# Where VectorE's side work stands in a fused adaLN block: a list paced by a model, evictions taken back from ScalarE, constants multiplied in the opening

## The edit

Side work is no longer bound to steps written by hand: side_lists orders it by head, step_times and side_steps place it by assumed costs and by the evictions that are due, and every engine reads the places from AT. The sums of wmod reach from head 0 to head 9 (before: 0 to 10, with ten of them in head 2), and the units M 3, M 4 and M 5 stand in heads 4, 6 and 10 instead of 2, 3 and 14. The last layer norm of tiles 0 to 3 is done in heads 11 to 13, from rows read back from DRAM, and h2 has two buffers. VALUES is empty: VectorE evicts all of K and V. The addition of beta to x is an accumulating DMA and no longer an operation of GpSimd, and its operand BETGA is F32. In head 0 the V units 1 and 2 are exchanged. Eleven matmuls of constants (awake) are put into the opening. GATED is 11 instead of 12, and the expert unit of tile 11 comes later among the jobs. The O units still add the row bo + bv wo by one matmul each.

```diff
     if h == 0:
-        u += [("V", 0, 1), ("V", 0, 2), ("V", 0, 3), ("Q", 0, 2), ("Q", 0, 3)]
+        u += [("V", 0, 2), ("V", 0, 1), ("V", 0, 3), ("Q", 0, 2), ("Q", 0, 3)]
         u += [("T", 1, 0), ("T", 1, 1)] + [("Q", 1, j) for j in range(4)]
     elif h == 1:
...
     elif g <= LAST:
         if h % 2 == 0:
             u += [("Q", g, j) for j in range(4)] + [("K", g, 0), ("K", g, 1)]
-            if h == 2:
-                u += [("M", 3, 0), ("M", 3, 1)]
+            if h == 4:
+                u = [("M", 3, 0), ("M", 3, 1)] + u
+            if h == 6:
+                u = [("M", 4, 0), ("M", 4, 1)] + u
+            if h == 10:
+                u += [("M", 5, 0), ("M", 5, 1)]
         else:
             u += [("K", g, 2), ("K", g, 3)] + [("V", g, j) for j in range(4)]
-            if h == 3:
-                u += [("M", 4, 0), ("M", 4, 1)]
     if h == 14:
-        u += [("G", 0, 0), ("M", 5, 0), ("M", 5, 1), ("O", 13, 0), ("O", 13, 1)]
+        u += [("G", 0, 0), ("O", 13, 0), ("O", 13, 1)]
     if h in EARLY:
         u += [("E", t, j) for t in EARLY[h] for j in range(2)]
...
-SUMS = ([(0, s) for s in (13, 15, 17, 27, 29, 31)] + [(1, s) for s in (4, 6, 26, 28, 30)]
-        + [(2, s) for s in (2, 7, 9, 11, 13, 18, 20, 22, 26, 28)] + [(3, s) for s in (7, 9, 13)]
-        + [(4, 17), (4, 24)] + [(h, 24) for h in range(5, 11)])
+UNIT_US = {"T": 0.44, "C": 0.44, "Q": 1.74, "K": 1.74, "V": 1.73, "O": 1.73, "B": 1.73, "M": 1.05,
+           "R": 0.22, "E": 1.73, "G": 2.5}
+
...
+def step_times():
+
+    blocks = [1.15] * BLOCKS * NT
+    for k in range(len(FIRST), len(ORDER)):
+        u = ORDER[k]
+        first = ENDS[k - 1] + 1 if k > len(FIRST) else 0
+        for m in range(first, ENDS[k] + 1):
+            blocks[m] += UNIT_US[u[0]] / (ENDS[k] + 1 - first)
+    clock = [0.0]
+    for n in range(NSTEP + 8):
+        clock.append(clock[-1] + max(1.95, blocks[min(n // 2, BLOCKS * NT - 1)]) / 2)
+    return clock
...
+DEFERRED = 4
+TURNS = list(range(DEFERRED, 10)) + [0, 1, 10, 2, 3, 11] + list(range(12, NT))
+
+
+def side_lists():
+
+    side = {h: [] for h in range(NT)}
+    side[1] = [("stat", 4), ("stat", 5), ("centre", 4), ("scale", 4), ("clamp", 0), ("spread", 0),
+               ("centre", 5), ("scale", 5), ("clamp", 1), ("spread", 1), ("sum", 24), ("sum", 25)]
+    side[2] = [("pre_stat", 0), ("sum", 26), ("pre_centre", 0), ("pre_scale", 0), ("sum", 27),
+               ("sum", 28), ("stat", 6), ("stat", 7), ("sum", 29)]
+    side[3] = [("pre_stat", 1), ("sum", 30), ("pre_centre", 1), ("pre_scale", 1), ("centre", 6),
+               ("scale", 6), ("centre", 7), ("scale", 7), ("sum", 31), ("sum", 32)]
+    for h in range(4, NT):
+        t = h - 2
+        g = h // 2 + 2
+        work = [("pre_stat", t), ("pre_centre", t), ("pre_scale", t)]
+        if h == 14:
+            work = [("pre_stat", t), ("gate_max", 0), ("pre_centre", t), ("pre_scale", t),
+                    ("gate_sum", 0), ("gate_keep", 0), ("gate_part", 0)]
+        more = {4: (33, 34, 35, 36), 5: (37, 38, 39), 6: (40, 41), 7: (42, 43), 8: (44, 45), 9: (46, 47)}
+        if h in (12, 13):
+            a = h - 11
+            work = [("new_stat", a), ("pre_stat", t), ("new_centre", a), ("new_scale", a),
+                    ("pre_centre", t), ("pre_scale", t)]
+            if h == 13:
+                work.append(("new_stat", 3))
+            work.append(("new_stat", t))
...
+SIDE = side_lists()
...
+def side_steps():
...
+    at, free = dict(HEAD0), 0.0
...
+        free = max(free, CLOCK[n]) + due[n]
+        nxt = next((m for m in range(n + 1, NSTEP) if due[m] > 0.0), NSTEP)
+        while left:
+            h, p = left[0]
+            soon = STEPS * h + (2 if p[0] == "pre_stat" else 0)
+            soon = max(soon, AFTER.get(p, 0))
+            if p[0] in LAG:
+                what, lag = LAG[p[0]]
+                lag += 2 if p[0] == "new_scale" and p[1] < DEFERRED else 0
+                soon = max(soon, at[what, p[1] | 1 if what == "stat" else p[1]] + lag)
+            if p[0] in ("clamp", "spread"):
+                soon = max(soon, 2 * ENDS[UNIT["M", 2, 1]] + 3)
+            if p[0] == "gate_max":
+                soon = max(soon, 2 * ENDS[UNIT["G", 0, 0]] + 3)
+            cost = COST.get(p[0], 1.35)
+            if n < soon or free + cost > CLOCK[nxt] + SLACK:
+                break
+            at[p] = n
+            free += cost
+            left.pop(0)
+    assert not left, left
+    for b in range(3, 6):
...
+POOLED = sorted([(AT["sum", k - 3] + 1, "row", k)
+                 for k in range(19, 48)]
+                + [(AT["spread", 1] + 2, "beta", 0), (AT["spread", 1] + 2, "beta", 1)]
+                + [(STEPS * (t + 1) + 16, "beta", t) for t in range(2, 12)]
+                + [])
...
+VALUES = []
...
-VALUES = [u for u in ORDER if u[0] in "KV" and u[1] in (1, 2) or u in (("K", 3, 0), ("K", 3, 1))]
...
-    BETGA = sb("BETGA", [128, DM], BF16)
...
+    BETGA = nc.alloc_sbuf_tensor_at("BETGA", [128, DM], F32, offset=at_raw + 4096)
...
+    H2 = [h2, nc.alloc_sbuf_tensor_at("h2b", [128, DM], BF16, offset=at_rbc + 2048)]
...
-        q.wait_ge(sem["w_in2"], 16)
+        q.wait_ge(sem["w_in0"], 16)
...
     def h2_trip(q, t):
-        q.wait_ge(sem["h2_done"], t + 1)
-        q.dma_start_transpose(h2T4[:, t, :, :], h2[:, :]).then_inc(sem["h2T_in"], 16)
+        k = TURNS.index(t)
+        q.wait_ge(sem["h2_done"], k + 1)
+        if t == 8:
+            q.wait_ge(sem["acc_step"], 48)
+        q.dma_start_transpose(h2T4[:, t, :, :], H2[k % 2][:, :]).then_inc(sem["h2T_in%d" % (k % 2)], 16)
+
+    def x_again(q, t):
+
+        if t < NT:
+            q.wait_ge(sem["xn_out%d" % (t % 2)], 16 * (t // 2))
+            q.dma_start(xr[t % 2][:, :], x_h.ap()[128 * t:128 * (t + 1), :]
+                        ).then_inc(sem["xr_in%d" % (t % 2)], 16)
+
+    def new_again(q, t):
+
+        if t < 2:
+            q.wait_ge(sem["hb_done"], NT - 1 + t)
+        else:
+            q.wait_ge(sem["h2_done"], TURNS.index(t - 2) + 1)
         q.wait_ge(sem["xn_out%d" % (t % 2)], 16 * (t // 2 + 1))
-        if t + 2 < NT:
-            q.dma_start(xr[t % 2][:, :], x_h.ap()[128 * (t + 2):128 * (t + 3), :]
-                        ).then_inc(sem["xr_in%d" % (t % 2)], 16)
...
     def x_and_beta(q, t):
-        if t < NT - 1:
-            q.wait_ge(sem["exp_done"], STEPS * (t + 1) + 28)
+        if t == 0:
+            q.wait_ge(sem["gamga_done"], 1)
+        if 2 <= t < 12:
+            q.wait_ge(sem["exp_done"], STEPS * (t + 1) + 16)
         q.wait_ge(sem["xr_in%d" % (t % 2)], 16 * (t // 2 + 1))
-        q.tensor_tensor(xr[t % 2][:, :], xr[t % 2][:, :], BETGA[:, :], ALU.add
-                        ).then_inc(sem["xrb_done"])
+        q.dma_start(xr[t % 2][:, :], BETGA[:, :], accum_op=ALU.add
+                    ).then_inc(sem["xrb_in%d" % (t % 2)], 16)
+
+    def stage_of(k):
...
+        awake(q, 5)
         for n in range(3):
             scores(q, n)
-        for _ in units(q, FIRST[RINGED:]):
+        for _ in units(q, FIRST[RINGED:-1]):
+            pass
+        awake(q, 6)
...
+        for _, what, k in POOLED:
+            if what == "row":
+                if k == 24:
+                    load_w(q, 3, wo_h)
+                    q.dma_start(bvcol[:, :], bv_h.ap().rearrange("a (f p) -> p (f a)", p=128),
+                                allow_slow_non_contiguous=True).then_inc(sem["bv_in"], 16)
+                if k == 32:
+                    q.dma_start(gw_bf[:, :].rearrange("p (f g) -> p f g", f=NFC),
+                                gw_h.ap().rearrange("(f p) g -> p f g", p=128)
+                                ).then_inc(sem["gw_in"], 16)
+                q.wait_ge(sem["acc_step"], k - 2)
+                load_row(q, k)
+            if what == "beta":
+                x_and_beta(q, k)
...
-            if (h, s) in SUMS:
-                accumulate(q, k)
-                k += 1
...
+            for what, t in (p for p in AT if AT[p] == n):
+                if what == "sum":
+                    accumulate(q, t)
```

More of the change, by code:

```diff
@@ new lines @@
+CLOCK = step_times()
+DEFERRED = 4
[23 more added lines that the diff above has]
+            work.append(("new_stat", t))
+            if h == 13:
+                work += [("new_centre", 3), ("new_scale", 3)]
+            work += [("new_centre", t), ("new_scale", t)]
+        if g <= LAST and h % 2 == 1:
+            work += [(w, i) for i in (2 * g, 2 * g + 1) for w in ("centre", "scale")]
+        if t >= DEFERRED and h not in (12, 13):
+            work += [("new_stat", t), ("new_centre", t), ("new_scale", t)]
+            if h == 11:
+                work += [("new_stat", 0), ("new_centre", 0), ("new_scale", 0)]
+        work += [("sum", k) for k in more.get(h, ())]
+        if g <= LAST and h % 2 == 0:
+            work += [("stat", 2 * g), ("stat", 2 * g + 1)]
+        side[h] = work
+    return side
@@ new lines @@
+SIDE = side_lists()
```

(147 more changed lines are left out.)

163 lines of the change are left out of this document (74 added, 89 removed).

## What the kernel has to compute

```python
# per batch element: x 2048x1024, all weights f32
mod = (silu(c) @ wmod).reshape(6, 1024)          # sa, ca, ga, sb, cb, gb
ga, gb = (2 * (g >= 0) - 1) * max(abs(g), 0.25)  # for g in (ga, gb)
h = layernorm(x) * (1 + ca) + sa
Q, K, V = h @ wq + bq, h @ wk + bk, h @ wv + bv  # each reshaped (16, 2048, 64)
attn = softmax(Q K^T / 8) V                      # per head, then back to 2048x1024
a = layernorm(attn @ wo + bo + h) * gamma + beta
x = x + ga * a
h2 = layernorm(x) * (1 + cb) + sb
g = softmax(h2 @ gate_w + gate_b)                # 8 experts
w = where(g >= 0.1, g, 0); w = w / sum(w)
out = x + gb * sum_e w[:, e] * (h2 @ ew[e] + eb[e])
```

## The kernel as it stood

| | |
|---|---|
| median of 3 runs | 1085.61 us (1084.9 to 1103.58) |
| profiled execution, its own time | 1083.71 us |
| its span | 1082.2 us |
| TensorE busy | 1016.5 us (94%) |
| VectorE busy | 650.2 us (60%) |
| ScalarE busy | 522.1 us (48%), nearly all of it before 640 us |
| GpSimd busy | 100.3 us (9%) |
| 512 exponentials on ScalarE | 492.1 us, 1025 ns each |

### Profiler output for the unedited kernel

One profiled execution on the slowest core, in us unless ns is written; L12 is line 12 of the kernel. 1 busy time (PEld: TensorE's weight loads), 2 busy tenths in 40 slices (PEclk: granted clock), 3 DMA queues, 4 the chain that ended last, 5 costly groups with the idle time before them and its releaser, 6 DMA issues.

```text
span 1082.2 us, 22466 instructions; the slowest of 8 cores (1078.1 to 1082.2 us)
## 1 busy us (share of the span) xinstructions
PE 1016.5 (94%) x9028; PEld 512.4 (47%) x9028; DVE 650.2 (60%) x830; ACT 522.1 (48%) x630; POOL 100.3 (9%) x138
## 2 busy tenths in 40 slices
PE   0769998999999999999998999999999999999998
PEld 0345645445555455655544444444444444444443
DVE  5536676666765667656446458435653334847976
ACT  1127977899999999999997960000000000000000
POOL 1200102101011110000121121011010100000000
PEclk9789999999999999999999999999999999999999
DMA  8996845453242522403266555555022222010033
GB/s 250 200 185 221 159 135 157 128 114 84 80 112 76 118 70 73 105 31 80 54 115 123 83 92 108 165 78 78 1 39 39 35 44 78 1 63 15 1 156 155
DMA packets 84232, 105.63 MB, mean 98 GB/s; under 512 B 51969, under 2 KB 58113, under 8 KB 84130
## 3 DMA queue, kind: packets, MB, share of 16 engines
q0 software_dynamic: 23312, 42.03, 21.1%
q1 hardware_dynamic: 57698, 62.15, 20.4%
q10 hardware_dynamic: 3120, 0.01, 0.2%
HBM read 101.90 MB, written 16.78 MB: 110 GB/s over the span
## 4 chain that ended last, share of the span: by engine, by line
PE 85%; DMA 6%; DVE 3%; DVEq 3%; issue 1%; ACT 1%; POOL 1%; ACTq 0%; SPq 0%; POOLq 0%
PE P L740 39%; PE P L680 12%; PE P L661 11%; PE P L587 9%; PE P L598 5%; PE P L619 5%; DMA wv_sb<-wv 4%; DMA mod<-wmod 2%; PE P L630 2%; ACT PT L515 1%; DVE mod L806 1%; DVEq L922 1%; PE P L623 1%; DVEq L905 1%; PE P L555 0%
## 5 line engine op out<-in xcount | busy, mean ns | idle before, releaser
L515 ACT ACTIVATE PT<-P 128x1024 bf16<-128x1024 f32 x512 | 492.1, 1025 | 66.1 <-PE P L663 56.8
L1123 DVE SCALAR_TENSOR_TENSOR facc<-P,wgate,facc 128x1024 bf16<-128x1024 f32 x88 | 113.0, 1284 | 139.2 <-PE P L740 137.9
L680 PEld LDWEIGHTS P<-Vt,PT 128*128 128x128 bf16 x4096 | 140.1, 98 | 116.6 <-issue 116.3
L680 PE MATMUL P<-Vt,PT 128*128 128x65 bf16 x4096 | 170.7, 195 | 7.3 <-DVE ct L906 6.6
L740 PE MATMUL P<-wv_sb,h2T 128*128 128x512 bf16 x512 | 112.1, 379 | 0.0
L740 PE MATMUL P<-wk_sb,h2T 128*128 128x512 bf16 x512 | 111.3, 379 | 0.0
L740 PE MATMUL P<-wo_sb,h2T 128*128 128x512 bf16 x512 | 110.8, 379 | 0.0
L740 PE MATMUL P<-wq_sb,h2T 128*128 128x512 bf16 x432 | 94.2, 379 | 0.0
L661 PE MATMUL P<-Qn,Kt 64*128 64x512 bf16 x256 | 82.8, 385 | 2.0 <-DVE Qx L877 1.9
L663 PE MATMUL P<-Qx,Kt 64*128 64x512 bf16 x256 | 82.9, 385 | 0.0
L661 PE MATMUL P<-Qx,Kt 64*128 64x512 bf16 x256 | 82.2, 381 | 0.6 <-ACT PT L515 0.6
(11 more groups left out here) (147 smaller groups left out, 911.3 us busy)
## 6 DMA issues: line engine op xcount, KB each, us to landing
mod<-wmod POOLq DMA_DIRECT2D x32, 512.0 KB, 4.9
xin<-x SPq DMA_DIRECT2D x16, 512.0 KB, 5.2
mod<-wmod SPq DMA_DIRECT2D x16, 512.0 KB, 10.0
xr<-x SPq DMA_DIRECT2D x16, 512.0 KB, 4.6
xnew<-xr SPq DMA_DIRECT2D x16, 512.0 KB, 2.6
wq_sb<-ew POOLq DMA_DIRECT2D x16, 256.0 KB, 6.2
wk_sb<-ew POOLq DMA_DIRECT2D x16, 256.0 KB, 6.0
wv_sb<-ew POOLq DMA_DIRECT2D x16, 256.0 KB, 6.2
```

The lines of the kernel that those rows point to most:

```text
L515: q.activation(PT[n % 4][:, :], S[n % 3][:, :], AF.Exp, bias=-3.0, scale=0.125).then_inc(sem["exp_done"])
L680: mm = q.matmul(pv3[:, b, :], cols(PT[n % 4], 4 * i + b, 128), v4[:, h % 4, 2 * p + i, :], start=(p == 0 and i == 0 and b == 0), stop=(p = ...
L1123: q.scalar_tensor_tensor(acc, ps[:, :], w, acc, ALU.mult, ALU.add).then_inc(sem["job_free"])
```

## Expected

TensorE was taken as the bound, with time to win where it idles or runs at a lower clock. Terms: 3.5 + 7 - 1 + 4 = 13.5 us, so 1072 us, range 1063 to 1084.

## On the chip

The kernel now needs 0.73% less time.

The changed kernel takes 1078.0 us (median of 4 runs, 1075.64 to 1078.64) against 1085.77 us of the kernel before, measured beside it: ratio 0.9927, 95% interval 0.9907 to 0.9947, about 7.9 us faster. Ratios leave out executions in a slower state of the chip, such as the one of 1103.58 us of the kernel before; medians keep them. Its profile, from the page: span, busy time of each engine, and GpSimd's DMA queue.

What follows compares the result with a forecast made beforehand.

Steps and rivals of the forecast that it cites:

- I expect 7 of these 11 us back: Heads 1 to 4: spreading VectorE's side work away from evictions wins 7 of 11 us of TensorE idle time and low clock.
- charged 1 us for the evictions: Heads 1 to 4: VectorE taking over ScalarE's evictions, while GpSimd's additions become accumulating transfers, costs 1 us.
- The opening, 3.5 us: Head 0: a V unit needing only the first half of wv runs ahead during the wait; with clock, about 3.5 us.
- The constants: Head 0: six constant matmuls before the V unit keep TensorE active; 1.7 us of clock given back.
- Head 14, 4 us: Head 14: two products of constants and VectorE's sign work move to head 10, where TensorE is full; 4 us won.
- The strongest way to a slower kernel: Heads 1 and 2: VectorE falls behind, 18 late evictions at some 1 us hold filler units; 1098 us, no separate chance given.

## Afterwards

### Why the prediction was right in direction and range, and which of its steps missed

The forecast was 1072 us, 13.5 us faster, with a range of 1063 to 1084. Measured were 1078.0 us, 7.9 us faster. Both sides of that were larger than forecast. Below, a head is the time from its first exponential to that of the next head, as the median of the eight cores.

- The main cause of the gain is where VectorE's side work stands in heads 2 and 3. In the kernel before, a norm's two halves and the next statistics ran in head 2 in one stretch of 5.6 us ahead of an eviction; TensorE idled 3.29 us, and the next Q unit ran at the 1.2 GHz level, 3.53 us instead of 1.91. Head 2 fell from 41.7 to 34.2 us and head 3 from 39.1 to 32.5. With the work of the norm after O put back to its old steps in these two heads, and as much of it as before, the changed kernel took 1087.29 us: 9.3 us more, all of it in these heads (4.9 and 4.4 us). TensorE's idle time in heads 1 to 4 was 12.3 us before, 1.8 in the changed kernel and 8.1 with the old steps.
- "I expect 7 of these 11 us back" in heads 1 to 4, less 1 us for evictions, was this mechanism with too small a size. The four heads won 15.6 us. The price of a pair of products of constants is 2.3 us (head 6 rose from 32.8 to 35.1 when it got one); one pair left the four heads, so 13.3 us are the rest, against the 6 forecast. The old places give back 9.3 of them, of which an unknown part is the copied statistics that stood in for work the change had moved away. The other 4 were not taken apart. The traces show two things that they can hold: GpSimd's addition, which made one operation of the long stretch 2.67 us instead of 1.28, and a wait of 1.73 us in head 3 for a V eviction of ScalarE, which stood 1.30 us for VectorE's statistics.
- The forecast charged 1 us for the evictions that went from ScalarE to VectorE, less what GpSimd's additions gave as transfers. With the evictions on ScalarE again the changed kernel took 1079.97 us and not 1078.0, so nothing was lost by them; with them on VectorE in the kernel before it took 1089.92, ratio 1.0029 (1.0013 to 1.0046). A charge is right for the old places only, and is some 3 us there.
- GpSimd's addition of beta was given no price of its own. At the new steps it would have cost some 17 us: with it in the changed kernel the time was 1095.12 us, and VectorE operations of 1.28 us took up to 3.2 us beside it. The forecast did not see that the accumulating transfer lets the new places stand.
- The opening, 3.5 us by letting another V unit run ahead of the one that waits for weights: step 16 of head 0 came at 90.4 us and not 93.6, 3.2 us earlier (medians of the cores). What the forecast missed is what stands behind it. VectorE now reaches a sum before its row of wmod has landed, waits 4.60 us for it, and evictions wait with it; steps 16 to 32 took 21.1 us instead of 16.0. With five of the sums at their old steps the kernel took 1073.41 us, 4.6 us less. The constants were to keep the clock up, for 1.7 us: without them step 16 comes 31.2 us after the first exponential (30.2 with them, 34.5 before) and the time is 1078.04 us, so the exchange of the V units gave all of this or nearly so.
- Head 14, 4 us by moving two products of constants and their sign work to head 10: the size was right, the reason wrong. Head 14 lost 6.9 us and head 10 gained 3.7. With the two units back in head 14 the time is the same, 1077.94 us, and heads 10, 14 and 15 together still take 4.3 us less than in the kernel before; so the gain is not the move. It lies in the other changes of head 14, the places of the side work and the gate of one tile fewer, which no run took apart.
- The late norm of tiles 0 to 3 was left out of the sum, as if it cost nothing. Head 12 went from 32.8 to 36.9 us and head 13 from 32.6 to 33.6. VectorE's waits of the changed kernel for transfers (us in total, times, longest) name one of the causes:

```profile
DVE mod L981 <- DMA mod<-wmod: 11.6, 7, 4.6
...
DVE st L1086 <- DMA xin<-xnew: 2.0, 1, 2.0
```

The first row has the wait of the opening. The second is the wait at the start of head 12 for a row of x that is read back; statistics and a norm's half follow it, then a chunk, for which TensorE idles 1.88 us. In head 12 VectorE also has one more norm, and TensorE idles 3.4 us in all. No run took these apart; what each costs stays open.

The strongest way to a slower kernel, VectorE falling behind with the evictions of heads 1 and 2 (18 at some 1 us each, 1098 us), did not come: with the new places TensorE's idle time in those two heads fell from 5.7 to 1.5 us. Even with the old places these evictions on VectorE cost some 3 us (ratio 1.0029) and not 18. The sum of this rival is also off: 1085.6 + 18 less the 3.5 us of the opening is 1100.1 us, not 1098.

### What to carry to other kernels

Where a queue of evictions shares one engine with side work, what counts is the longest run of side work between two evictions, not the engine's busy share. Here VectorE was busier after the change (660.0 us, 650.2 before) and TensorE waited less. Before work is given an earlier step on an engine that takes its list in order, look whether its data are there: sums ahead of their rows, with waits of 4.60 and 2.46 us, cost some 5 us, more than the opening had won. A gain in one stage can depend on a part that looks neutral, as here on the transfer that replaced GpSimd's addition; put such parts back one at a time.

### What the runs showed of the hardware that was not expected

- GpSimd's 128x1024 addition in f32 held up VectorE: a half of a norm, 1.28 us alone, took 3.21 us when it started 0.61 us after the addition, and ended 1.08 us after the addition's end. It works the other way too: this addition had begun 0.51 us before the end of another VectorE operation of 1.28 us and took 2.74 us, against 2.35 to 2.37 in the same kernel where none was running at its start. A copy of 0.42 us took 2.41 beside another addition.
- ScalarE's evictions can stand behind VectorE's side work: ScalarE waited 1.30 us for statistics that its reciprocal root needs, with an eviction of V behind it, and TensorE 1.73 us for that. With another run of statistics moved in front of those, it was 2.65 and 3.21 us.
- A stall of 3.3 us of TensorE in a stretch otherwise full cost a further 1.6 us by the clock (3.53 us for a unit of 1.91).
- The 16 accumulating transfers of 512 KB, 6.1 us each from issue to landing, stretched no VectorE operation of this kind on the slowest core: the longest of its norm halves and sums before 640 us took 1.29 us.
